# A token mixer and transformer layer: all weight chunks ahead of the token loop, half of A1 scaled from PSUM, panels eight to ten split at other places

## The chip, the cores and the metric

The kernel runs on all 8 cores of one Trainium2 chip. Each core takes 4 of the 32 sequences; nothing is exchanged between cores. The time is that of the slowest core in device microseconds (us), the median over runs. PE is TensorE, DVE VectorE, ACT ScalarE, POOL GpSimd, SP SyncE.

## The reference

A diagonal state-space layer makes 1024 channels for 128 tokens from the input W and complex powers; a class token is put in front; then comes attention with a layer norm before it and a feed-forward product with quantised weights, each added to its input.

```python
Wc = Wc * num * _reciprocal(den * Lam, EPS)
P = dt_Lambda[..., None] * pos - P_max[..., None]
K = jnp.einsum('chn,hnl->chl', Wc, jnp.exp(P))      # h = K.real
...
W_q = jnp.sum(alphas * bases.astype(x.dtype), axis=0)   # 4 x 1024 x 1024 bases of +-1
return jnp.einsum('bsi,oi->bso', x, W_q)
...
h = h + _L0_attn_ref(_layernorm(h, axis=-1), wq, wk, wv, wo)   # rope, causal mask, softmax
h = h + _L0_ffn_ref(_layernorm(h, axis=-1), bases, alphas)
```

## The kernel before

The program has two halves, `prelude` and `transformer`. In each, every engine runs its own list of instructions in order, and semaphores join them.

**Before the token loop (prelude).** An exponent 0 to 1023 is split into a sum of three parts D, C and A (8, 8 and 16 values). For each part the kernel has a magnitude `mag` (exponentials, ACT L437) and two sines (ACT L468 to L479), which are scaled with it: C1, C2 and D2 on POOL (L387, L390), A2 on POOL and A1 on DVE, each in four quarters (`scale_a2` L392, `scale_a1` L652), the first before the loop and the others at steps 1, 4 and 7 (`A_QUARTERS`). A2's phase is first made by POOL (L374), rounded by DVE (L590) and reduced by POOL (L381); ACT then takes its absolute value (L475) and the two sines (L477, L479).

**Weight chunks.** Beside this PE makes the feed-forward weights from the bases, in 8 chunks of 128 outputs: 96 matmuls of a base block with `pick` (a diagonal of alphas, made by POOL, L368) into one of two PSUM tensors `pW` (L699). ACT copies a chunk to `wfs` (`copy_weights`, L447), and SP stores two chunks at a time to `wf` in DRAM (`store_weights`). The bases come in 1 MB loads that POOL issues (`load_bases` L352), four at the start, each later one when the chunk four before it is multiplied. Six chunks are made before the loop; chunks 6 and 7 (`LATE`) are made after steps 2 and 5, in `pW[1]` alone, since the loop's own results use `pW[0]`.

**Token loop.** 16 steps of 8 channels. POOL makes two products of a step, B2 (L416) and G2 (L417); DVE makes three operations (L681, L682, L685), of which L681 and L682 have an operand in PSUM and L681's result is there; PE multiplies (L719), ACT evicts (L493), SP stores to `x_tok`. Three buffers (`DEEP`) let POOL and DVE run ahead of PE. In between ACT normalises rows that SP reloads from `x_tok` (quarter 1 after step 9), PE transposes them, and the first two weight panels are split: high part on ACT (L533, panel one after step 5, panel zero after step 9), low part on DVE (L668, before step 9) and POOL (L422).

**Attention and feed-forward (transformer).** A product in f32 is made of three matmuls of rounded high and low parts (L1311). The weights come in panels of 1 MB, 0 to 9 from the inputs and 10 to 13 from `wf`, through two staging tensors. `split` rounds a panel on ACT (L1111), `low` subtracts on DVE (L1230, panels up to 8) or on POOL (L1053, panels from 9), and a panel's load waits for the low part of the panel two before it. `schedule` writes out one list of steps that all engines walk, each taking its own kinds. Attention has 8 units of 16 head tiles; for unit u each of four quarters has scores `sc`, exponentials `ex`, transposes `t`, with `pv`, `on`, `rb` (POOL's spread of the reciprocals, L1080), `a` (PE turns the spread, L1424), `ac`, `am`, `al`, `tl` following. The table `fill` puts other work after quarter (u, j): the query products `q`, whose rotation ends on POOL (L1091, L1094), `split` and `low`, `sums` of output panels on POOL (L1069), class products `oc`, output products `o` as (panel, sequence, half), and norms (`ms`, `m`, `y`), whose power is on POOL (L1043).

```python
pe.wait_ge(roped, ROPES["q", 4 * kb + 3] + 1)          # scores of a unit
pe.wait_ge(spread, u + 1)                              # "a"
sp.wait_ge(split_low, n - 1)                           # load of panel n
need(pool, wf_ready, c - NBASE + 1)                    # load of base c
```

Of the kernel before, what the change touches and what calls it, by code (L numbers as in the profile page):

```python
# [15 lines left out]
P = 128  # L16
# [85 lines left out]
def prelude(nc, mem, io, block, scope):  # L102
# [5 lines left out]
    LATE = 6  # L108
# [11 lines left out]
    CHUNK_AFTER = {2: LATE, 5: LATE + 1}  # L120
    STORE_AFTER = {1: 2, 6: 3}
    ROWS_AFTER = {4: 0, 9: 1, 12: 2}
    A_QUARTERS = {1: 1, 4: 2, 7: 3}
    with ExitStack() as ctx:
# [109 lines left out]
        scaled = sem("p_scaled")  # L234
        a1_scaled = sem("p_a1_scaled")
# [66 lines left out]
        def _(sp):  # L302
# [19 lines left out]

            def load_quarter(q):
# [10 lines left out]
            for i in range(STEPS):  # L334
# [3 lines left out]
                if i in STORE_AFTER:  # L338
                    store_weights(STORE_AFTER[i])
# [9 lines left out]
        def _(pool):  # L349
# [25 lines left out]

            pool.wait_ge(a_round, 1)
            make_pick(range(2, CHUNKS))
            load_bases(NBASE)
# [48 lines left out]
        def _(act):  # L427
# [13 lines left out]
            def copy_weights(n):  # L441
# [5 lines left out]
                nc.scalar.activation(wfs[p % 2][:, :, P * (n % 2):P * (n % 2) + P], pW[min(n, LATE) % 2 if n < LATE else 1][:],  # L447
# [17 lines left out]
            nc.scalar.activation(D1a[:], D2, ACT.Abs).then_inc(d_abs, 1)  # L465
            act.wait_ge(c_phase, 2)
# [10 lines left out]
            nc.scalar.activation(A1[:], A1[:], ACT.Sin, scale=-TURN, bias=signs[:, 6:7]).then_inc(a_sin, 1)  # L477
            copy_weights(3)
            nc.scalar.activation(A2, A2, ACT.Sin, scale=TURN).then_inc(a_sin, 1)  # L479
            for n in range(4, LATE):  # L480
                copy_weights(n)
# [7 lines left out]
            for i in range(STEPS):  # L489
# [4 lines left out]
                if i in CHUNK_AFTER:  # L494
                    copy_weights(CHUNK_AFTER[i])
# [42 lines left out]
        def _(dve):  # L538
# [151 lines left out]
        def _(pe):  # L690
            def weights(n):
                pe.wait_ge(pick_ready, 1 if n < 2 else 2)
                pe.wait_ge(base_loaded[n % NBASE], 16 * (n // NBASE + 1))

                need(pe, wf_copied, n - 1 if n < LATE else n)
                for b in range(PER):
                    for i in range(IC):
                        for k in range(NPARTS):
                            last = nc.tensor.matmul(pW[n % 2 if n < LATE else 1][:, i, OB * b:OB * (b + 1)],  # L699
# [4 lines left out]

            for n in range(LATE):
                weights(n)
            pe.wait_ge(wf_copied, LATE - 1)
            for i in range(STEPS):
# [14 lines left out]
                if i in CHUNK_AFTER:  # L723
                    weights(CHUNK_AFTER[i])
                if i in TURN_AFTER:
                    t = TURN_AFTER.index(i)
                    pe.wait_ge(rows_ready, t + 1)
                    if t == 0:
                        pe.wait_ge(mem["const_loaded"], 48)
                        pe.wait_ge(wf_copied, CHUNKS)  # L730
# [28 lines left out]
def schedule():  # L759
# [20 lines left out]
        (2, 1): [("q", 7)], (2, 2): [("split", 8), ("oc", 0), ("sums", 8)], (2, 3): [("oc", 1)],  # L780
        (3, 0): o(0, 0, 0) + [("low", 8)], (3, 1): o(0, 0, 1), (3, 2): [("split", 9), ("oc", 2)],
        (3, 3): o(0, 0, 2) + [("low", 9), ("sums", 9)],
        (4, 0): o(0, 0, 3), (4, 1): o(1, 0, 0, 1), (4, 2): [("oc", 3)] + o(1, 0, 2) + [("ms", CLS)], (4, 3): o(1, 0, 3) + [("m", CLS)],
# [3 lines left out]
        (8, 0): y(0)[1:] + o(2, 1, 0) + [("m", 1)], (8, 1): o(2, 1, 1) + [("split", 10), ("low", 10)] + y(1)[:1],  # L787
# [722 lines left out]
```

## Time and profile before

| | |
|---|---|
| median of 3 runs | 323.22 us (322.58 to 323.3) |
| the profiled execution | 322.1 us |
| its span on the slowest core | 320.3 us (cores 316.9 to 320.3) |
| PE busy | 267.4 us, 83% |
| DVE, ACT, POOL busy | 204.5, 163.9, 157.1 us |
| mean granted clock of the cores | 0.925 to 0.946 |

The span goes from the first to the last instruction of the slowest core; 1.8 us of the time lie around it. All times inside are from the span's start. A share of busy time is an average over stages with different limits.

### The profile page before, as it was taken

What the parts mean: (1) busy time and instruction counts of PE and PEld (TensorE: products, weight loads), DVE (VectorE), ACT (ScalarE), POOL (GpSimd) and SP (SyncE); (2) the same over time, 40 slices, a digit from 0 to 9 for tenths busy, and PEclk for the clock granted to TensorE, in tenths of its full rate; (3) what the DMA queues carried; (4) which work ended last, traced back from release to release, by engine and by line L of the source; (5) the groups of instructions that cost most, each with busy time, mean ns of one, the idle gap of its engine ahead of it and who ended that gap; (6) DMA issues with size and microseconds to landing.
All of it is one profiled execution on the core that took longest, in us unless ns stands there. A gap on an engine that the chain in (4) does not pass through costs nothing.

```text
span 320.3 us, 7667 instructions; the slowest of 8 cores (316.9 to 320.3 us)
## 1 busy us (share of the span) xinstructions
PE 267.4 (83%) x3084; PEld 241.5 (75%) x3084; DVE 204.5 (64%) x371; ACT 163.9 (51%) x446; POOL 157.1 (49%) x129
## 2 busy tenths in 40 slices
PE   0447347759699999999999886999999899999996
PEld 0446347658699988997867665877977789999996
DVE  3899978789655744376958693896897575421111
ACT  3989724375816040047866894878888624210000
POOL 3659999999720475831594819110010616760000
PEclk9967757987789999999999997999999999999999
DMA  6965999664583582303023030300000030511111
GB/s 178 344 233 199 309 299 308 183 198 115 121 220 124 137 274 117 133 0 128 18 121 131 0 134 1 133 2 0 3 1 2 0 133 2 180 38 49 35 49 51
DMA packets 17203, 37.66 MB, mean 118 GB/s; under 512 B 9840, under 2 KB 12432, under 8 KB 13840
## 3 DMA queue, kind: packets, MB, share of 16 engines
q1 hardware_dynamic: 15872, 28.76, 29.3%
q0 software_dynamic: 1152, 8.39, 7.9%
q8 instruction: 25, 0.41, 0.6%
q14 instruction: 10, 0.08, 0.1%
q10 hardware_dynamic: 144, 0.02, 0.0%
HBM read 24.57 MB, written 8.40 MB: 103 GB/s over the span
## 4 chain that ended last, share of the span: by engine, by line
PE 67%; DVE 7%; POOL 7%; issue 7%; ACT 6%; DMA 4%; SPq 0%; DVEq 0%; ACTq 0%; POOLq 0%
PE pI L1311 34%; PE pS L1311 16%; PE pT L1416 4%; PE pW L719 4%; PE pO L1433 2%; DMA p_delta<-in_delta 2%; PE pS L1405 2%; ACT pr L1139 2%; POOL work L416 2%; DMA wfs<-x_tok 2%; PE pW L699 2%; POOL C L387 1%; ACT pt L1151 1%; PE pI L1345 1%; POOL work L417 1%
## 5 line engine op out<-in xcount | busy, mean ns | idle before, releaser
L1139 ACT ACTIVATE pr<-pr,top 128x128 f32<-128x128 f32 x128 | 49.5, 393 | 22.9 <-DVE top L1257 22.9
L1311 PE MATMUL pI<-w,th 128*128 128x256 f32 x208 | 40.4, 294 | 4.2 <-issue 2.9
L699 PE MATMUL pW<-pick,base 128*128 128x32 bf16 x768 | 21.2, 183 | 22.8 <-POOL pick L368 16.8
L719 PE MATMUL pW<-work 128*64 128x64 f32 x512 | 24.8, 269 | 16.3 <-DVE work L685 10.0
L699 PEld LDWEIGHTS pW<-pick,base 128*128 128x128 bf16 x768 | 20.5, 100 | 23.3 <-POOL pick L368 16.9
L1311 PEld LDWEIGHTS pI<-w,th 128*128 128x128 f32 x208 | 33.1, 196 | 6.3 <-issue 4.2
L1296 DVE TENSOR_TENSOR x<-pI,x 128x256 f32<-128x256 f32 x37 | 15.5, 420 | 34.3 <-PE pI L1311 34.1
L719 PEld LDWEIGHTS pW<-work 128*64 128x64 f32 x512 | 22.7, 181 | 18.1 <-issue 15.1
L1091 POOL TENSOR_TENSOR rs<-rs,rope 128x512 f32<-128x512 f32 x10 | 16.8, 1676 | 33.3 <-DVE rs L1205 20.8
L1151 ACT ACTIVATE pt<-pT 128x512 f32<-128x512 f32 x32 | 18.9, 591 | 22.5 <-PE pT L1416 19.2
L1311 PE MATMUL pI<-w,tl 128*128 128x256 f32 x104 | 29.9, 287 | 0.0
L1311 PE MATMUL pI<-wh,th 128*128 128x256 f32 x96 | 28.2, 294 | 0.0
L1311 PE MATMUL pI<-wh,tl 128*128 128x256 f32 x96 | 27.2, 283 | 0.0
L1311 PE MATMUL pI<-wl,th 128*128 128x256 f32 x96 | 27.1, 283 | 0.0
L1139 ACT ACTIVATION_READ_ACCUMULATOR pr<-pr,top 128x1 f32 x128 | 24.6, 192 | 0.0
L1080 POOL COPY last_tokens<-rec 128x512 f32<-128x512 f32 x8 | 6.8, 853 | 34.1 <-DVE rec L1265 34.1
L1416 PE MATMUL pT<-ident,pr 128*128 128x128 f32 x128 | 20.0, 280 | 3.7 <-ACT pt L1151 3.6
L1253 DVE TENSOR_TENSOR pr<-pS,mask 128x512 f32<-128x512 f32 x32 | 21.6, 674 | 2.1 <-PE pS L1405 2.1
L1257 DVE TENSOR_REDUCE top<-pr 128x4 f32<-128x516 f32 x32 | 22.1, 691 | 1.1
L416 POOL TENSOR_TENSOR work<-C,phase 128x512 f32<-128x512 f32 x16 | 20.7, 1296 | 1.7 <-PE pW L719 1.5
L1311 PE MATMUL pI<-th,w 128*128 128x512 f32 x64 | 20.8, 397 | 0.0
L1311 PEld LDWEIGHTS pI<-w,tl 128*128 128x128 f32 x104 | 20.4, 196 | 0.0
(243 smaller groups left out, 770.9 us busy)
## 6 DMA issues: line engine op xcount, KB each, us to landing
stage<-in_panels SPq DMA_DIRECT2D x10, 1024.0 KB, 6.0
base<-in_bases POOLq DMA_DIRECT2D x8, 1024.0 KB, 9.0
wf<-wfs SPq DMA_DIRECT2D x4, 1024.0 KB, 6.5
stage<-wf SPq DMA_DIRECT2D x4, 1024.0 KB, 5.2
x<-x_tok SPq DMA_DIRECT2D x4, 512.0 KB, 10.8
out_tokens<-x SPq DMA_DIRECT2D x16, 128.0 KB, 1.9
x_tok<-xk SPq DMA_DIRECT2D x10, 128.0 KB, 3.8
wfs<-x_tok SPq DMA_DIRECT2D x2, 512.0 KB, 4.8
```

Of the source, the lines that this page charges most:

```text
L416: G_.tensor_tensor(b_view(B2[i % DEEP]), *b_product(C2, D2, i), ALU.mult).then_inc(b2_ready, 1)
L699: last = nc.tensor.matmul(pW[n % 2 if n < LATE else 1][:, i, OB * b:OB * (b + 1)], base[n % NBASE][:, b, P * i:P * (i + 1)], pick[:, NPART ...
L719: last = nc.tensor.matmul(pK[i % 2][64 * r:64 * r + NB * NA, q * NBT:(q + 1) * NBT], G[u][:, h * NB * NA:(h + 1) * NB * NA], b[u][:, h * N ...
L1080: nc.gpsimd.tensor_copy(recb.rearrange("p (m j d) -> p m j d", m=4, j=4), rec[u % 2][:].rearrange("p (j m) -> p m j", m=4).unsqueeze(3) .b ...
L1091: nc.gpsimd.tensor_tensor(both(rs[r % 2][:]), both(rs[r % 2][:]), sin, ALU.mult).then_inc(sin_done, 1)
L1139: last = nc.scalar.activation(v, v, ACT.Exp, scale=-1.0, bias=top[par][:, 4 * j + m:4 * j + m + 1], accum_out=sums[par][:, 4 * j + m:4 * j ...
L1151: nc.scalar.activation(pt[j][:], pT[:], ACT.Copy).then_inc(pt_copied, 1)
L1253: V_.tensor_tensor(v, four(pS[j]), mask[:].unsqueeze(1).broadcast_to([P, 4, T]), ALU.add).then_inc(masked, 1)
L1257: V_.tensor_reduce(tops(top[par], j), with_zero(pr[par], j), AX.X, ALU.min).then_inc(top_ready, 1)
L1296: V_.tensor_tensor(res, bank[:, 0:PW], res, ALU.add).then_inc(item_taken, 1)
L1311: last = nc.tensor.matmul(out, lhs(a, i), rhs(b, i), start=(i == blocks.start and k == 0), stop=(i == blocks.stop - 1 and k == 2))
L1416: last = nc.tensor.transpose(pT[:, m * T:(m + 1) * T], pr[u % 2][:, c:c + T], ident[:])
```

## The change

The six kinds of edits: PE makes all eight chunks before the loop, in both PSUM tensors, and ACT's copies and SP's stores move with them; the picks of chunks 2 to 7 are made in two pieces; the base loads 4 to 7 are issued before POOL's reduction of A2; A's sines are taken as a first quarter and the other three; the upper half of A1 is copied to `pW[1]` (`a_lifted`) and DVE's last two scalings read it there; in attention steps of `fill` are moved.

```diff
-    LATE = 6
-    CHUNK_AFTER = {2: LATE, 5: LATE + 1}
-    STORE_AFTER = {1: 2, 6: 3}
...
+            store_weights(2)
+            store_weights(3)
...
+            load_bases(NBASE)
+            load_bases(NBASE + 1)
             pool.wait_ge(a_round, 1)
-            make_pick(range(2, CHUNKS))
-            load_bases(NBASE)
+            make_pick(range(2, 4))
+            make_pick(range(4, CHUNKS))
+            load_bases(NBASE + 2)
+            load_bases(NBASE + 3)
 
             pool.wait_ge(c_phase, 2)
             G_.tensor_tensor(A2, A2, whole[:, 0:SZ["A"]], ALU.subtract).then_inc(a_reduced, 1)
-            load_bases(NBASE + 1)
...
                 G_.tensor_tensor(t[:], t[:], mpart("C"), ALU.mult).then_inc(scaled, 1)
-                load_bases(NBASE + 2 + k)
...
+                if quarter == 1:
+                    pool.wait_ge(a_sin, 4)
...
             nc.scalar.activation(D1a[:], D2, ACT.Abs).then_inc(d_abs, 1)
+            copy_weights(2)
+            copy_weights(3)
             act.wait_ge(c_phase, 2)
...
-            copy_weights(2)
+            copy_weights(4)
             act.wait_ge(a_reduced, 1)
             nc.scalar.activation(A1[:], A2, ACT.Abs).then_inc(a_abs, 1)
+            copy_weights(5)
             act.wait_ge(a_abs, 1)
...
+            for quarters in (range(0, 1), range(1, A_CUTS)):
+                a_sines(A1, 0, quarters)
+                a_sines(A2, 1, quarters)
+            copy_weights(6)
+            copy_weights(7)
+            act.wait_ge(a_sin, 4)
+            act.wait_ge(wf_copied, CHUNKS)
+            nc.scalar.activation(flat[1], A1[:, SZ["A"] // 2:SZ["A"]], ACT.Copy).then_inc(a_lifted, 1)
...
             def scale_a1(quarter):
-                v = a_cut(A1[:], quarter)
-                V.tensor_tensor(v, v, a_cut(mpart("A"), quarter), ALU.mult).then_inc(a1_scaled, 1)
+                v = source = a_cut(A1[:], quarter)
+                if quarter == 1:
+                    dve.wait_ge(a_sin, 3)
+                elif quarter > 1:
+                    dve.wait_ge(a_lifted, 1)
+                    source = flat[1][:, SZ["A"] // A_CUTS * (quarter - 2):SZ["A"] // A_CUTS * (quarter - 1)]
+                V.tensor_tensor(v, source, a_cut(mpart("A"), quarter), ALU.mult).then_inc(a1_scaled, 1)
...
-            for n in range(LATE):
+            for n in range(CHUNKS):
                 weights(n)
-            pe.wait_ge(wf_copied, LATE - 1)
+            pe.wait_ge(wf_copied, CHUNKS - 1)
...
-                if i in CHUNK_AFTER:
-                    weights(CHUNK_AFTER[i])
...
-        (2, 1): [("q", 7)], (2, 2): [("split", 8), ("oc", 0), ("sums", 8)], (2, 3): [("oc", 1)],
+        (2, 0): [("oc", 0), ("split", 8)], (2, 1): [("q", 7), ("sums", 8)], (2, 2): [("low", 8), ("split", 9)], (2, 3): [("oc", 1)],
...
-        (8, 0): y(0)[1:] + o(2, 1, 0) + [("m", 1)], (8, 1): o(2, 1, 1) + [("split", 10), ("low", 10)] + y(1)[:1],
+        (8, 0): y(0)[1:] + o(2, 1, 0) + [("m", 1)], (8, 1): o(2, 1, 1) + y(1)[:1],
```

POOL before the loop, before the change (the base tensors are numbered; L368 makes picks, L387 scales C):

```order
L374 TENSOR_TENSOR phase<-turns,eshift 128x2048
L368 TENSOR_TENSOR pick<-p_deltab,alpha_part 128x2304
L355 DMA base0<-in_bases 128x4096
L381 TENSOR_TENSOR phase<-phase,work 128x2048
L355 DMA base1<-in_bases 128x4096
L387 TENSOR_TENSOR C1<-C1,mag 128x1024
L355 DMA base2<-in_bases 128x4096
L387 TENSOR_TENSOR C2<-C2,mag 128x1024
L355 DMA base3<-in_bases 128x4096
L390 TENSOR_TENSOR phase<-phase,mag 128x1024
```

and with it:

```order
L373 TENSOR_TENSOR phase<-turns,eshift 128x2048
L354 DMA base0<-in_bases 128x4096
L354 DMA base1<-in_bases 128x4096
L367 TENSOR_TENSOR pick<-p_deltab,alpha_part 128x768
L367 TENSOR_TENSOR pick<-p_deltab,alpha_part 128x1536
L354 DMA base2<-in_bases 128x4096
L354 DMA base3<-in_bases 128x4096
L384 TENSOR_TENSOR phase<-phase,work 128x2048
L389 TENSOR_TENSOR C1<-C1,mag 128x1024
```

All four loads now stand ahead of the reduction of A2 (`phase<-phase,work`), and none between the scalings.

DVE in attention from unit 2's last score to unit 3's second (`QT` and `rs` are the last query's rotation, L1230 is `low`, `x` an output product), before:

```order
L1265 RECIPROCAL rec1<-ecls1 128x16
L1204 TENSOR_TENSOR QT<-pI0,rope 128x512
L1205 STREAM_SHUFFLE rs1<-pI0 128x512
L1301 TENSOR_TENSOR xc<-pI1,xc 32x256
L1241 SCALAR_TENSOR_TENSOR tl<-ob,vcol,th 128x4x128
L1301 TENSOR_TENSOR xc<-pI0,xc 32x256
...
L1296 TENSOR_TENSOR x<-pI1,x 128x256
L1230 TENSOR_TENSOR w1<-stage0,w1 128x2048
L1269 TENSOR_TENSOR ob<-pO,ob 128x512
```

and with the change:

```order
L1284 RECIPROCAL rec1<-ecls1 128x16
L1223 TENSOR_TENSOR QT<-pI1,rope 128x512
L1224 STREAM_SHUFFLE rs1<-pI1 128x512
L1249 TENSOR_TENSOR w1<-stage0,w1 128x2048
L1260 SCALAR_TENSOR_TENSOR tl<-ob,vcol,th 128x4x128
L1320 TENSOR_TENSOR xc<-pI0,xc 32x256
...
L1315 TENSOR_TENSOR x<-pI1,x 128x256
L1288 TENSOR_TENSOR ob<-pO,ob 128x512
```

The subtraction for panel eight has moved from unit 3's first output product to right behind the last query's shuffle.

POOL in the same place (`wsum0` are panel eight's sums, `w0` panel nine's low part, the COPY a spread of reciprocals), before:

```order
L1094 TENSOR_TENSOR QT<-QT,rs1 128x512
L1069 TENSOR_TENSOR wsum0<-stage0 128x512
L1069 TENSOR_TENSOR wsum0<-wsum0,stage0 128x512 x2
L1080 COPY last_tokens<-rec0 128x512
L1053 TENSOR_TENSOR w0<-stage1,w0 128x512 x4
```

and with the change:

```order
L1113 TENSOR_TENSOR QT<-QT,rs1 128x512
L1088 TENSOR_TENSOR wsum0<-stage0 128x512
L1088 TENSOR_TENSOR wsum0<-wsum0,stage0 128x512 x2
L1072 TENSOR_TENSOR w0<-stage1,w0 128x512 x4
L1099 COPY last_tokens<-rec0 128x512
```

Panel nine's low part now stands ahead of the spread of unit 2.

## Rows read from the trace of the kernel before

**Rows 1.** The page's chain that ended last, by engine

```profile
PE 67%; DVE 7%; POOL 7%; issue 7%; ACT 6%; DMA 4%; SPq 0%; DVEq 0%; ACTq 0%; POOLq 0%
```

**Rows 2.** Timeline, 0 to 60 us: start, duration, engine, instruction [idle before, releaser]

```profile
10.59 1.47 POOL L368 TENSOR_TENSOR pick<-p_deltab,alpha_part 128x768 bf16<-128x768 bf16 x1 [6.99 <-DVE alpha_part L568]
12.03 3.67 POOL L374 TENSOR_TENSOR phase<-turns,eshift 128x2048 f32<-128x2048 f32 x1
12.12 5.17 PE L699 MATMUL pW<-pick,base 128*128 128x32 bf16 x192 [12.12 <-POOL pick L368]
24.23 2.38 ACT L468 ACTIVATE C<-C,small 128x1024 f32<-128x1024 f32 x2 [1.47 <-DVE C L600]
24.28 4.54 POOL L381 TENSOR_TENSOR phase<-phase,work 128x2048 f32<-128x2048 f32 x1 [1.82 <-DVE C L600]
28.79 0.57 POOL L355 DMA_DIRECT2D base<-in_bases  x1
31.33 2.00 ACT L477 ACTIVATE A<-A,small 128x2048 f32<-128x2048 f32 x1
35.24 2.38 POOL L390 TENSOR_TENSOR phase<-phase,mag 128x1024 f32<-128x1024 f32 x1
35.94 2.14 ACT L447 ACTIVATE wfs<-pW 128x1024 f32<-128x1024 f32 x2
```

**Rows 3.** The tile base: its eight loads, from issue to landing

```profile
DMA to landing us min/median/max: 5.1/9.0/16.8
```

**Rows 4.** Timeline of the token loop, 39 to 82 us

```profile
50.02 0.88 DVE L654 TENSOR_TENSOR A<-A,mag 128x512 f32<-128x512 f32 x1
50.31 1.51 POOL L416 TENSOR_TENSOR work<-C,phase 128x512 f32<-128x512 f32 x1
56.18 1.07 POOL L416 TENSOR_TENSOR work<-C,phase 128x512 f32<-128x512 f32 x1 [0.77 <-PE pW L719]
66.09 2.93 DVE L668 TENSOR_TENSOR w<-stage,w 128x2048 fp32r<-128x2048 f32 x1 [1.27 <-ACT w L533]
74.02 2.05 SPq L99 DMA_DIRECT2D wfs<-x_tok  x1
79.79 1.06 ACT L507 ACTIVATE D1a<-wfs 128x1024 f32<-128x1024 f32 x1 [2.30 <-DMA wfs<-x_tok]
```

**Rows 5.** Windows, the token loop: length, busy us (count) of each engine, PEclk, DMA share, GB/s

```profile
39.01:81.69 42.68, 28.29 (x657) 26.40 (x657) 35.63 (x54) 20.28 (x42) 41.14 (x37) 0.76 0.72 212
```

**Rows 6.** Timeline of attention, parts of 115 to 200 us

```profile
115.91 2.27 DVE L1230 TENSOR_TENSOR wl<-stage,wh 128x2048 fp32r<-128x2048 f32 x1
116.09 3.24 POOL L1091 TENSOR_TENSOR rs<-rs,rope 128x512 f32<-128x512 f32 x1 [2.14 <-DVE rs L1205]
...
175.87 1.27 POOL L1091 TENSOR_TENSOR rs<-rs,rope 128x512 f32<-128x512 f32 x1 [1.53 <-DVE rs L1205]
178.54 1.17 PE L1405 MATMUL pS<-KT,QT 32*128 32x128 f32 x32 [0.71 <-POOL QT L1094]
188.40 0.60 PE L1424 MATMUL pO<-ident,last_tokens 128*128 128x128 f32 x4
191.22 4.96 POOL L1053 TENSOR_TENSOR w<-stage,w 128x512 fp32r<-128x512 f32 x4 [3.62 <-ACT w L1111]
196.28 0.76 PE L1311 MATMUL pI<-w,th 128*128 128x256 f32 x2 [2.90 <-issue]
```

**Rows 7.** Windows, the stretch behind the wait for panel nine

```profile
196.28:199.90 3.62, 3.62 (x18) 3.62 (x19) 0.69 (x2) 0.00 (x0) 3.46 (x3) 0.54 0.00 0
```

**Rows 8.** Timeline of attention's end, 251 to 262 us

```profile
251.40 5.46 POOL L1053 TENSOR_TENSOR after_queries<-stage,after_queries 128x512 fp32r<-128x512 f32 x4 [1.60 <-ACT after_queries L1111]
252.58 0.66 PE L1345 MATMUL pI<-ident,xn 128*128 128x128 f32 x4 [1.43 <-DVE tl L1244]
257.84 0.55 POOL L1043 TENSOR_TENSOR rstd<-mv,minus_half 128x1 f32<-128x1 f32 x1 [0.98 <-DVE mv L1182]
260.88 0.60 PE L1345 MATMUL pI<-ident,xn 128*128 128x128 f32 x4
```

More of the change, by code:

```diff
@@ L234, in prelude @@
         scaled = sem("p_scaled")
+        a_lifted = sem("p_a_lifted")
         a1_scaled = sem("p_a1_scaled")
@@ L472, in _, with a_sines @@
             nc.scalar.activation(D2, D2, ACT.Sin, scale=TURN).then_inc(d_sin, 1)
-            copy_weights(2)
+            copy_weights(4)
             act.wait_ge(a_reduced, 1)
             nc.scalar.activation(A1[:], A2, ACT.Abs).then_inc(a_abs, 1)
+            copy_weights(5)
             act.wait_ge(a_abs, 1)
[L477 to L481, printed above, removed]
+            def a_sines(t, which, quarters):
+                v = t[:, SZ["A"] // A_CUTS * quarters.start:SZ["A"] // A_CUTS * quarters.stop]
+                if which == 0:
+                    nc.scalar.activation(v, v, ACT.Sin, scale=-TURN, bias=signs[:, 6:7]).then_inc(a_sin, 1)
+                else:
+                    nc.scalar.activation(v, v, ACT.Sin, scale=TURN).then_inc(a_sin, 1)
+            for quarters in (range(0, 1), range(1, A_CUTS)):
[6 more added lines that the diff above has]
+            nc.scalar.activation(flat[1], A1[:, SZ["A"] // 2:SZ["A"]], ACT.Copy).then_inc(a_lifted, 1)
             def high_parts(t):
@@ L691, in weights @@
             def weights(n):
-                pe.wait_ge(pick_ready, 1 if n < 2 else 2)
+                pe.wait_ge(pick_ready, 1 if n < 2 else 2 if n < 4 else 3)
                 pe.wait_ge(base_loaded[n % NBASE], 16 * (n // NBASE + 1))
-                need(pe, wf_copied, n - 1 if n < LATE else n)
+                need(pe, wf_copied, n - 1)
                 for b in range(PER):
@@ L698, in weights @@
                         for k in range(NPARTS):
-                            last = nc.tensor.matmul(pW[n % 2 if n < LATE else 1][:, i, OB * b:OB * (b + 1)],
+                            last = nc.tensor.matmul(pW[n % 2][:, i, OB * b:OB * (b + 1)],
                                                     base[n % NBASE][:, b, P * i:P * (i + 1)],
@@ L728, in _ @@
                     if t == 0:
+                        pe.wait_ge(a1_scaled, A_CUTS)
                         pe.wait_ge(mem["const_loaded"], 48)
@@ L779, in schedule @@
         (1, 0): [("split", 6)], (1, 1): [("low", 6), ("q", 5)], (1, 2): [("split", 7), ("sums", 7), ("q", 6)], (1, 3): [("low", 7)],
-        (2, 1): [("q", 7)], (2, 2): [("split", 8), ("oc", 0), ("sums", 8)], (2, 3): [("oc", 1)],
-        (3, 0): o(0, 0, 0) + [("low", 8)], (3, 1): o(0, 0, 1), (3, 2): [("split", 9), ("oc", 2)],
-        (3, 3): o(0, 0, 2) + [("low", 9), ("sums", 9)],
-        (4, 0): o(0, 0, 3), (4, 1): o(1, 0, 0, 1), (4, 2): [("oc", 3)] + o(1, 0, 2) + [("ms", CLS)], (4, 3): o(1, 0, 3) + [("m", CLS)],
+        (2, 0): [("oc", 0), ("split", 8)], (2, 1): [("q", 7), ("sums", 8)], (2, 2): [("low", 8), ("split", 9)], (2, 3): [("oc", 1)],
+        (3, 0): o(0, 0, 0) + [("low", 9)], (3, 1): o(0, 0, 1) + [("sums", 9)], (3, 2): [("oc", 2)],
+        (3, 3): o(0, 0, 2),
+        (4, 0): o(1, 0, 0), (4, 1): o(1, 0, 1) + o(0, 0, 3), (4, 2): [("oc", 3)] + o(1, 0, 2) + [("ms", CLS)], (4, 3): o(1, 0, 3) + [("m", CLS)],
         (5, 0): y(CLS)[:1] + o(2, 0, 0), (5, 1): o(2, 0, 1), (5, 2): y(CLS)[1:] + o(2, 0, 2), (5, 3): o(2, 0, 3),
@@ L786, in schedule @@
         (7, 0): o(1, 1, 0) + [("m", 0)], (7, 1): o(1, 1, 1), (7, 2): o(1, 1, 2) + y(0)[:1], (7, 3): o(1, 1, 3) + [("ms", 1)],
-        (8, 0): y(0)[1:] + o(2, 1, 0) + [("m", 1)], (8, 1): o(2, 1, 1) + [("split", 10), ("low", 10)] + y(1)[:1],
-        (8, 2): o(2, 1, 2) + y(1)[1:], (8, 3): o(2, 1, 3) + [("ms", 2)] + o(3, 0, 0),
+        (8, 0): y(0)[1:] + o(2, 1, 0) + [("m", 1)], (8, 1): o(2, 1, 1) + y(1)[:1],
+        (8, 2): o(2, 1, 2) + y(1)[1:] + [("split", 10), ("low", 10)], (8, 3): o(2, 1, 3) + [("ms", 2)] + o(3, 0, 0),
     }
```

6 lines of the change are left out of this document (1 added, 5 removed).

## The prediction

> **What bounds the kernel now.** I read the chain of waits first [rows 1]: PE holds 67% of it, DVE and POOL 7% each. What is not PE lies in three places, and the change touches all three. The rest is dense matmul and can only shift.
>
> The first place is the start. From 24.28 us the chain is POOL: the subtraction on A2 (4.54 us), the scalings of C1 and C2, that of D2 from 35.24. A base load is issued ahead of each of these three scalings, 0.57 us of POOL each [rows 2].
>
> The second is the token loop, 39.01 to 81.69 us. POOL is busy 41.14 of 42.68 us, PE 28.29 [rows 5]: POOL sets the pace. A product of POOL takes 1.07 us, but 1.51 us beside DVE's scaling of an A1 quarter (0.88 us, both operands in SBUF) [rows 4]. POOL waits twice for PE, 0.77 us each time (the row of one is shown), when the matmuls of chunks six and seven have made PE late. DVE waits 1.27 us at 66.09 for panel one's high part, since ScalarE had stood waiting for chunk seven. Behind this hangs the reload of 512 KB of token rows, issued at 74.02 after step 9's store; ScalarE waits 2.30 us for it, to 79.79 [rows 4].
>
> The third is attention. PE waits 0.71 us for the last query's rotation on POOL, and 2.90 us until 196.28, when POOL's low part of panel nine (191.22, 4.96 us) has ended [rows 6]. PE then runs 3.62 us at a granted clock of 0.54, nearly its lower level of 1.2 GHz [rows 7]. Later it waits 1.43 us until 252.58, behind panel ten's high part on ScalarE, which ended just before POOL's low part began at 251.40 [rows 8].
>
> **Part one, up to the loop.** Chunks 0 and 1 end at 12.12 + 5.17 = 17.29 us. POOL's product for A ends at 15.7. So load 4 is issued at about 15.8, and load 5, which waits for chunk 1, at 17.3; POOL is free at 17.9. A pick of 768 columns (1.47 us) now suffices for chunks 2 and 3, which run from 19.5 to 24.8, 2.6 us each [rows 2]. Load 7 waits for chunk 3, so POOL begins the subtraction at 25.4 instead of 24.28, 1.1 us late. It gets back three issues, 1.7 us. C1 starts at about 29.9, D2 at 34.8, the first product at 38.6: with something lost in starts, **-0.4 us**. Moving the issues is worth little, since the last of them still stands in front of the subtraction.
>
> ScalarE must keep up. Six copies (two took 2.14 us) now stand among the sines. From chunk 3's end at 24.8: copy 3 to 25.8, the sines of C (2.38 us) to 28.2, those of D, of the same length together, to 30.5, copy 4 to 31.5, absolute value of A (2.0 us) to 33.5, copy 5 to 34.5, a quarter of both sines to 35.7 [rows 2]. POOL wants that at 37.2: hidden, with 1.5 us of cover. The other quarters, copies 6 and 7 and the lift end near 41.7, when the first products are being multiplied. Beyond its cover every microsecond of ScalarE moves the loop by one.
>
> The trace's eight base issues show no long one: the one printed took 0.57 us [rows 2]. The SBUF page of the Trainium skill (section "SBUF: two separate sides") speaks against this part of the change: descriptors of a DMA issued from GpSimd are held up while VectorE runs a two-port operation. By that rule load 5, issued beside DVE's long rounding of A, would come late, and if it waits for that operation's end the -0.4 us would be nearly gone; nothing in the sum uses this.
>
> **Part two, the loop.** Lifting half of A1 lets two of the three A1 scalings inside the loop read one operand from PSUM. The other DVE operations of a step read PSUM too and leave POOL at 1.07 us, so two products drop from 1.51: **-0.9 us** (0 if the lift frees nothing). With chunks 6 and 7 gone from the loop, POOL's two waits go: **-1.5 us**. PE's 28.29 us held two chunks of 2.6; the 23.1 left are 1.4 us a step, against over 2.1 of POOL. DVE would be at panel one's subtraction 0.4 + 0.9 + 0.8 = 2.1 us earlier than 64.8 and finds the high part ready: 62.7 instead of 66.09, 3.4 us. The row load follows it and I take **-0.2 us** beyond POOL's 2.8 for that. Together -3.0. Ends: -0.5, if a transfer or ScalarE holds the loop's end, and -4 us.
>
> **Part three, panels eight and nine.** DVE's low part of panel eight now comes right behind the last query's shuffle. The POOL rotation of that query starts there too, at 175.87. The same pair met at 115.91: beside DVE's 2.27 us a rotation took 3.24 us, where it takes 1.27 alone [rows 6]. So the scores of unit 3 start near 180.7 instead of 178.54: **+2.1 us**. POOL then has the sums of panel eight (three operations of 1.3 us) to 184.6, low nine to 189.6, and only then the spread of unit 2, to 190.2. PE would reach the turn that needs it at 188.9 at full clock, or near 190.3 if the 2.9 us of idling before the scores halve its clock. Either way it goes on at 190.3, not at 188.40: 1.9 us late. Low nine is then ready. The old wait of 2.90 us and what the lower clock cost behind it (3.62 us for what full clock does in 1.95: 1.7 us) are gone. Net 1.9 - 2.9 - 1.7 = -2.7; with a little for new small waits, **-2.6 us**. The stall moves ahead of the scores, and ahead of the spread. Ends: 0 and -4.4.
>
> **Part four, panel ten.** The 1.43 us go, but the high part now starts behind the second transpose's copy, at 252.2, and ends at 254.2; POOL's low ten (5.46 us) ends at 259.6. The rsqrt of the next norm waits behind it in POOL's stream: 259.6 instead of 257.84. The norm's transposes came at 260.88 and could have come 1.4 us sooner; now they start at 261.2 [rows 8]. DVE stands in this norm too, with the unit's last division queued behind it. **+0.3 us**; ends -1.4 and +1.
>
> Sum: -3.0 - 2.6 + 0.3 = -5.3. The profiled execution took 322.1 us (its span 320.3), so it would take 316.8. The runs shown have a median of 323.2, 1.1 above; against it the forecast is **317.9 us**. Less than 0.2% (0.65 us) can hardly be told from no change.
>
> **Rivals.**
> - *Attention gives nothing.* The late rotation and low nine ahead of the spread cost as much as the old wait, the lower clock twice. For it: 2.9 us of waiting were followed by it once. Against: the second wait absorbs the slow stretch. -3.0 + 0.3 = -2.7: 320.5 us. Chance 0.18.
> - *More is gained.* POOL gets in ahead of DVE at 175.9, so that DVE waits and not PE, and panel ten's wait goes whole. -3.0 - 3.7 - 1.4 = -8.1: 315.1 us. Chance 0.15.
> - *The loop keeps its length*, as the row reload and ScalarE hold its end. For it: the 2.30 us at 79.79. Against: the reload itself hangs on DVE. -0.5 - 2.6 + 0.3 = -2.8: 320.4 us. Chance 0.08.
> - *Slower: a late base in ScalarE's order.* Copy 4 now stands before all of A's sines. If base 4 lands L after 15.8, A2's first quarter is ready at 15.8 + L + 2.6 (chunk) + 4.0 (two copies, absolute value) + 1.2 (sines) = 23.6 + L. POOL wants it at 37.2, so it costs L - 13.6. Landing took 5.1 to 16.8 us, median 9.0 [rows 3]. At 16.8 it costs 3.2, still not slower; it decides at L = 19.6. At 21 it costs 7.4 and the time is 325.3 us. For it: loads 4 and 5 queue behind four others. Against: none took so long. Chance 0.06.
> - *It doesn't do what it says*: each gain is met by another wait, 323 us. Chance 0.03.
>
> **How the numbers follow.** The forecast has 0.50. The range 314.4 to 321.6 holds it with its ends, the two cases near 320.5, and most of the large gain; the slower case, the null and the far end of the large gain stay out. Faster by over 0.2%: 0.50 + 0.15 + 0.18 and half of 0.08 = 0.87; slower 0.08, with some of the last two cases; the same 0.05.
>
> **What would show it.** The subtraction on A2 at about 25.4, the first product at 38.6; A1's last two scalings near 0.7 us; no wait of POOL for PE; PE's dense part 3.0 us sooner. In attention a rotation of 3.2 us, PE waiting nearly 3 us before unit 3's scores, then a wait for the spread, none for panel nine. Near 260 a wait for the norm, none near 252. It would be wrong if PE waited under 1 us before unit 3's scores, if ScalarE waited for a chunk before A's sines, or if the dense part came less than 1.5 us sooner.

## The result and the profile after it

The change made the kernel slower: 326.61 us median of 4 runs (325.98 to 327.22) against 323.26 of 4 runs of the kernel before (322.58 to 324.08). The ratio is 1.011, 95% interval 1.0083 to 1.0136. The forecast was 317.9 us. The profiled execution's span is 324.3 us, on core 5.

I take the three parts of the program from the profiled executions as means over all eight cores, since single cores differ by up to 4 us. The marks are POOL's first product of the loop and PE's first matmul of the dense part (L1311 before, L1330 now).

| us, mean of 8 cores | before | after | change | forecast |
|---|---|---|---|---|
| start to the loop's first product | 39.6 | 43.6 | +4.0 | -0.4 |
| from there to the dense part | 47.8 | 49.1 | +1.3 | -2.6 |
| from there to the end | 231.6 | 229.9 | -1.7 | -2.3 |

The chain of waits of the changed kernel, by engine, against [rows 1]:

```profile
PE 63%; POOL 18%; issue 7%; DVE 4%; ACT 4%; DMA 3%; SPq 0%; DVEq 0%; POOLq 0%; ACTq 0%
```

POOL has gone from 7% to 18% of the chain: the dense part has not grown, the prelude has. Two places of its timeline say why. The first, on core 5, is ahead of the loop (start, duration, engine, line, what, and in brackets the idle time before it and who ended it):

```profile
24.84 0.56 PE L719 MATMUL pW<-pick,base 128*128 128x32 bf16 x15
29.68 3.56 PE L719 MATMUL pW<-pick,base 128*128 128x32 bf16 x128 [4.29 <-issue]
```

```profile
24.15 0.60 POOL L354 DMA_DIRECT2D base<-in_bases  x1 [0.36 <-PE pW L719]
31.16 0.54 POOL L354 DMA_DIRECT2D base<-in_bases  x1 [6.41 <-PE pW L719]
31.71 4.58 POOL L384 TENSOR_TENSOR phase<-phase,work 128x2048 f32<-128x2048 f32 x1
44.63 1.32 POOL L419 TENSOR_TENSOR work<-C,phase 128x512 f32<-128x512 f32 x1 [0.17 <-POOL phase L397]
```

PE starts chunks 2 and 3 at 21.1 and stops for 4.29 us behind their 154th matmul, in the middle of chunk 3, waiting for nothing that the profile names. Base load 7 waits for that chunk, so it is issued at 31.16, and the subtraction on A2 that stands behind it starts at 31.71, not at 25.4. ScalarE stands before the copy of the same chunk for 5.33 us, with C's sines behind it. The first product comes at 44.63; before it was at 39.01 [rows 5].

The second place is in the loop, POOL and DVE of core 5:

```profile
67.91 1.06 POOL L419 TENSOR_TENSOR work<-C,phase 128x512 f32<-128x512 f32 x1
68.65 7.55 DVE L688 TENSOR_TENSOR w<-stage,w 128x2048 fp32r<-128x2048 f32 x1
68.94 1.04 POOL L420 TENSOR_TENSOR work<-U,phase 128x512 f32<-128x512 f32 x1
...
73.01 1.04 POOL L420 TENSOR_TENSOR work<-U,phase 128x512 f32<-128x512 f32 x1
74.02 2.59 POOL L409 TENSOR_TENSOR p_rstd<-p_var,minus_half 128x1 f32<-128x1 f32 x1
80.31 1.07 POOL L419 TENSOR_TENSOR work<-C,phase 128x512 f32<-128x512 f32 x1 [3.70 <-PE pW L739]
81.20 0.39 SPq L99 DMA_DIRECT2D wfs<-x_tok  x1
```

DVE's subtraction for panel one took 2.93 us [rows 4]. Now it takes 7.55 to 7.56 us on every core. POOL's five products behind its start take the 1.04 to 1.06 us that they take alone: DVE does not get on until POOL's row of products ends. POOL is by then as far ahead as its three buffers let it, waits 3.70 us for PE, and the row reload is issued at 81.20, where it was at 74.02 [rows 4]. Of these 7.2 us 5.6 are the later start of the loop on this core (44.63 against 39.01).

### The profile page after: what moved, and what is told of

It reads as the page before. It is cut to its first block, busy times and chain, and to the rows that moved or that the text cites. A ratio compares the mean times of both kernels' runs of the same rounds, so it can differ in the third digit from the quotient of the medians.

```text
span 324.3 us, 7674 instructions; the slowest of 8 cores (319.4 to 324.3 us)
## 1 busy us (share of the span) xinstructions
PE 268.6 (83%) x3084; PEld 241.4 (74%) x3084; DVE 210.5 (65%) x371; ACT 165.3 (51%) x449; POOL 158.0 (49%) x130
## 4 chain that ended last, share of the span: by engine, by line
PE 63%; POOL 18%; issue 7%; DVE 4%; ACT 4%; DMA 3%; SPq 0%; DVEq 0%; POOLq 0%; ACTq 0%
PE pI L1330 32%; PE pS L1330 15%; POOL work L419 5%; POOL work L420 4%; PE pT L1435 4%; PE pW L719 3%; DMA p_delta<-in_delta 3%; PE pS L1424 3%; PE pO L1452 2%; ACT pr L1158 2%; POOL after_queries L1072 2%; POOL phase L397 2%; POOL C L389 1%; PE pI L1364 1%; POOL rs L1110 1%
## 5 line engine op out<-in xcount | busy, mean ns | idle before, releaser
L1330 PE MATMUL pI<-w,th 128*128 128x256 f32 x208 | 39.2, 288 | 1.3 <-DVE x L1315 1.2
L739 PE MATMUL pW<-work 128*64 128x64 f32 x512 | 26.2, 280 | 15.6 <-DVE work L705 10.4
L739 PEld LDWEIGHTS pW<-work 128*64 128x64 f32 x512 | 24.1, 190 | 17.6 <-DVE work L702 8.8
L1110 POOL TENSOR_TENSOR rs<-rs,rope 128x512 f32<-128x512 f32 x10 | 18.7, 1874 | 31.8 <-DVE rs L1224 20.4
L1330 PEld LDWEIGHTS pI<-w,th 128*128 128x128 f32 x208 | 32.3, 191 | 2.5 <-DVE x L1315 1.5
L1330 PE MATMUL pI<-w,tl 128*128 128x256 f32 x104 | 29.4, 282 | 0.0
L1330 PE MATMUL pI<-wh,th 128*128 128x256 f32 x96 | 28.3, 295 | 0.0
L1330 PE MATMUL pI<-wh,tl 128*128 128x256 f32 x96 | 27.2, 283 | 0.0
L1330 PE MATMUL pI<-wl,th 128*128 128x256 f32 x96 | 27.1, 283 | 0.0
L1330 PEld LDWEIGHTS pI<-wh,th 128*128 128x128 f32 x96 | 18.3, 191 | 4.0 <-issue 4.0
L1330 PE MATMUL pI<-th,w 128*128 128x512 f32 x64 | 20.8, 396 | 0.0
L1330 PEld LDWEIGHTS pI<-w,tl 128*128 128x128 f32 x104 | 19.9, 191 | 0.0
```

The source lines that it names most:

```text
L739: last = nc.tensor.matmul(pK[i % 2][64 * r:64 * r + NB * NA, q * NBT:(q + 1) * NBT], G[u][:, h * NB * NA:(h + 1) * NB * NA], b[u][:, h * N ...
L1110: nc.gpsimd.tensor_tensor(both(rs[r % 2][:]), both(rs[r % 2][:]), sin, ALU.mult).then_inc(sin_done, 1)
L1330: last = nc.tensor.matmul(out, lhs(a, i), rhs(b, i), start=(i == blocks.start and k == 0), stop=(i == blocks.stop - 1 and k == 2))
```

## The experiments

Each ratio is against the kernel before, measured in the same batch, with its 95% interval. "First stop" is PE's idle time behind matmul 154 of the second pair of chunks.

**1 and 2. The table of attention alone, and the prelude alone.** In `new_fill` the kernel before has the new `fill`; in `old_fill` the changed kernel has the old one.

> The kernel before with the changed table of attention alone; prelude as before. Theory (attention gained what was forecast, the prelude lost it all): in the two traces the stretch from the first dense matmul of the prelude to the end is 2.4 us shorter after the change, so this kernel takes 323.3 - 2.4 = 320.9 us, 0.993 of the time before. Rival (the gain in attention is no gain but the later start of everything, a transfer or a lower clock that fell otherwise because of the prelude): 323.3 or more, ratio 1.000. Trace, by the theory: the last query's rotation on POOL 3.2 us instead of 1.27, PE waiting about 3 us before unit 3's scores, no wait of PE for panel nine at 196.

> The changed kernel with the table of attention of before, so the new prelude alone. Theory (the new prelude costs about 5 us, the new table gives back 2.4): 326.6 + 2.4 = 329.0 us, 1.018 of the time before. Rival (the table is what costs): 323 us or less.

`new_fill`: 322.08 us, ratio 0.9966 (0.9939 to 0.9993). `old_fill`: 327.9 us, 1.0144 (1.011 to 1.0179). The table gains 1.1 and 1.3 us, half of what was expected, and the prelude loses 4.7. The sign of both was as expected. The interval of `old_fill` overlaps with that of the changed kernel (1.0083 to 1.0136), so the second of the two gains alone would not be told from none.

**3. POOL waits for DVE's subtraction** (`port_for_low`).

```diff
                 norm_parts(i)
+                if i == 10:
+                    pool.wait_ge(key_low, 1)
```

> The changed kernel, in which POOL waits after step 10's product pair until DVE's low part of panel one has ended. Theory B (POOL, which no longer waits for PE, runs its products back to back and keeps DVE from the port they share: 7.55 us for a subtraction that took 2.28 to 3.05 before, and the row reload issued at 81.20 instead of 74.02): the subtraction takes 3.5 us or less, POOL loses 1 to 3 us at step 10 that it later lost to PE anyway (3.70 us), the rows are reloaded 3 to 4 us sooner, and the time is 2 to 4 us less than the changed kernel's, 322.6 to 324.6. Rival A alone (all of the loss is made before the loop; DVE's late subtraction is hidden behind ScalarE and POOL): the subtraction is short but the time stays within 0.7 us of 326.6, or POOL's wait makes it 1 us longer.

322.14 us, ratio 0.9964 (0.9947 to 0.9981): 4.5 us less than the changed kernel, from one added wait. DVE's subtraction takes 3.48 us on all cores. This is theory B (the "port" is its name for what POOL and DVE cannot use at once), and it is larger than I had put it.

**4. The waits for chunk 3 moved** (`waits_moved`).

```diff
-            load_bases(NBASE + 2)
-            load_bases(NBASE + 3)
             pool.wait_ge(c_phase, 2)
             G_.tensor_tensor(A2, A2, whole[:, 0:SZ["A"]], ALU.subtract).then_inc(a_reduced, 1)
+            load_bases(NBASE + 2)
+            load_bases(NBASE + 3)
...
             copy_weights(2)
-            copy_weights(3)
...
+            copy_weights(3)
             copy_weights(4)
```

> The changed kernel; base loads 6 and 7 stand behind POOL's subtraction on A2, and the copy of chunk 3 behind the sines of C. PE still makes all eight chunks before the loop. Theory A (PE stops for 2.8 to 4.5 us in the middle of chunk 3, and POOL and ScalarE pass this on only because a wait for chunk 3 stands in front of the subtraction and of the sines): PE stops as before, but the subtraction begins near 25 instead of 31.71, the first product near 39 to 40 instead of 44.63, and the time is 3.5 to 5 us less than the changed kernel's, 321.6 to 323.1. Rival (the late first product comes from ScalarE's longer order, six copies ahead of A's sines, or from the late landing of bases 6 and 7): the first product stays past 43 and the time within 1 us of 326.6. Rival B (the loop's end is set by DVE's subtraction against POOL, not by its start): the loop starts sooner and the dense part by less than half of that.

326.25 us, 1.0081 (1.0054 to 1.0108). The subtraction starts at 25.6 and the first product at 39.7 on the mean of the cores, as theory A says, and nothing is gained: the loop is now 52.0 us long. On core 0 PE goes on as follows.

```profile
28.82 6.42 PE L719 MATMUL pW<-pick,base 128*128 128x32 bf16 x230 [2.65 <-issue]
38.11 0.78 PE L719 MATMUL pW<-pick,base 128*128 128x32 bf16 x25 [2.87 <-issue]
42.95 2.08 PE L719 MATMUL pW<-pick,base 128*128 128x32 bf16 x71 [4.06 <-issue]
```

The last chunk ends at 51.4, POOL has filled its buffers and waits 4.80 us for PE. Theory A was half of it: PE's idle time in the chunks comes to 10.9 us a core here (9.7 in the changed kernel, 0.5 before), and it delays the loop by one way or another. But 2.6 us of it come from the edit itself: loads 6 and 7 are issued later, and PE waits for them at the first matmul of chunks 6 and 7. The 2.87 us above are such a wait, though the row says "issue": it ends at 38.11, and base load 6 landed at 38.02. So this kernel does not show what the sooner start alone is worth. Rival B's part is there too, at 7.1 to 7.6 us.

**5 and 6. Where the stops come from.** `early_loads` is the kernel before with loads 4 and 5 behind the product for A; `loads_later` is the changed kernel with these two behind the picks.

> The kernel before, in which base loads 4 and 5 are issued right behind POOL's product for A, as in the changed kernel, and nothing else. Theory A1 (PE's stops in the chunks come when the DMA engines are full: 367 GB/s from 15 to 20 us and 415 from 20 to 25 in the changed kernel, 223 and 264 before): the stop behind 154 matmuls of the second pair of chunks, 0 to 1.05 us in the kernel before, is now 2 us or more on most cores, though PE does nothing else than before; the sines of C do not wait for a chunk here, so the loop starts within 0.7 us of before, and the time is 0.997 to 1.004 of before. Rival A2 (the stops come from PE's own rate: in the changed kernel six chunks follow one another without a pause): no stop over 1.1 us.

> The changed kernel, in which base loads 4 and 5 stand behind the two picks instead of ahead of them. Theory A1 (full DMA engines): PE's first stop falls from 2.8 to 4.5 us to 1 us or less, POOL's subtraction starts at 26 to 28 us instead of 28.7 to 31.7; chunk 4 waits for its base. DVE's subtraction against POOL stays at 7.55 us. Time 0 to 3 us less than the changed kernel's, 323.5 to 326.6. Rival A2 (PE's own rate): the first stop is as long as before.

`early_loads`: 323.4 us, 1.0003 (0.9972 to 1.0033). With 406 to 423 GB/s from 20 to 25 us on the eight cores, the first stop is 0.83 to 1.88 us on all eight cores, where before five of eight had none and the longest was 1.05. On five cores that is beyond the rival's bound of 1.1, on none does it reach the 2 us of the theory. The changed kernel stops there for 2.78 to 4.53 us at 390 to 426 GB/s, so the rate of this stretch alone does not set the length. `loads_later`: 325.82 us, 1.0072 (1.0037 to 1.0108). The first stop is 0 to 1.98 us, so the loads move it. PE's idle time in the chunks stays at 10.0 us a core, and the last chunk ends at 47.5 instead of 47.0. But it is not the same idle time: 3.5 us of it stand at the first matmul of chunk 4 or 6, as on core 7,

```profile
29.13 2.56 PE L719 MATMUL pW<-pick,base 128*128 128x32 bf16 x90 [4.59 <-issue]
```

where base load 4 landed at 29.04. All ten waits of this kind in this kernel end 0.09 us behind the landing of the chunk's base: they are waits for a base that was asked for late, as was expected. The stops inside the chunks fell from 9.7 to 6.5 us a core. So less traffic did relieve PE, and the late bases took the gain back.

**7. A quarter of the data** (`small_bases`), with the wait of experiment 3.

```diff
-                pool.dma_start(base[c % NBASE][:], io["bases"][:, PER * c:PER * (c + 1)]).then_inc(
+                few = PER if c < NBASE else PER // 4
+                pool.dma_start(base[c % NBASE][:, 0:few], io["bases"][:, PER * c:PER * c + few]).then_inc(
```

> The changed kernel with POOL's wait at step 10, whose base loads 4 to 7 bring a quarter of their data (256 instead of 1024 KB; the feed-forward weights of chunks 4 to 7 are then made in part of old bases, so the output is not the reference's). PE's, ScalarE's and POOL's instructions are all as before. Theory A1 (PE's stops come when the DMA engines are full): the first stop falls from 2.8 to 4.5 us to under 0.5, and the sum of all stops in the chunks from about 10 us to under 3; the last chunk ends near 38 to 40 instead of 44.7 to 49.7; the subtraction on A2 starts near 25.5 and POOL's first product of the loop near 39, as was predicted for the change; the time is 3 to 4.5 us under that of the same kernel with whole loads: 317.5 to 319. Rival A2 (PE's own rate): stops and times as before, 322.

320.63 us, 0.9903 (0.9864 to 0.9941), 1.5 us under `port_for_low` (2.0 by the ratios). This kernel leaves out three quarters of bases 4 to 7, so its output is not the reference's. The stops fall from 9.6 to 4.2 us a core and the last chunk ends at 41.2 instead of 46.5, with PE's instructions unchanged: it is the traffic, and not PE's own rate. But 4.2 us remain, and time and loop start (40.5) fall short of what was expected. The wf stores and constants were still moved.

**8. DVE's subtraction in four** (`low_in_four`).

```diff
+                    for c in range(4):
+                        s = slice(512 * c, 512 * c + 512)
```

> The changed kernel, in which DVE's subtraction for panel one is cut into four of 512 columns; POOL waits for nothing new. Theory B1 (the port goes from one engine to the other between instructions, and one long DVE instruction loses it each time that POOL has the next one ready): DVE gets in between POOL's products, as the scalings of A1 do (0.88 us beside a product of 1.51), the four take 3.5 to 4.5 us together, three or four of POOL's products take 1.5 instead of 1.06 us, and the time is 322 to 323.5 us, near that of the kernel in which POOL waits (322.1). Rival B2 (POOL keeps the port for as long as it has work, whatever the length of DVE's instruction): the four take 7 us or more together and the time stays at 326.6.

327.16 us, 1.0106 (1.0033 to 1.018). B1 falls. The four instructions of core 6, as a group (duration in ns: least, median, most):

```profile
L690 DVE TENSOR_TENSOR w<-stage,w x4: 677/679/5953, 68.2 to 75.2; 128x512 fp32r<-128x512 f32 x4
```

The first piece waits 5.3 us, the other three take 0.68 each. The length of DVE's instruction is not what keeps it out.

**9. POOL waits for itself** (`own_wait`).

```diff
+                if i == 10:
+                    pool.wait_ge(g2_ready, i)
                 G_.tensor_tensor(b_view(B2[i % DEEP]), *b_product(C2, D2, i), ALU.mult).then_inc(b2_ready, 1)
+                if i in (9, 10):
+                    pool.wait_ge(b2_ready, i + 1)
```

> The changed kernel; POOL waits for its own last product before each of the next three products (G2 of step 9, B2 and G2 of step 10), and for nothing of DVE. Theory B3 (DVE gets the port only in a gap of POOL's stream; products that follow one another 1.02 us apart leave none, 0.2 us is enough): DVE's subtraction takes 2.6 to 3.5 us instead of 7.55, one product of POOL about 3.1 us, and the time is 321.0 to 322.5 us, no more than in the kernel where POOL waits for DVE (322.1). Rival B2 (POOL keeps the port until it has run out of work altogether): 7.5 us as before, time 326 to 327.

321.09 us, 0.9936 (0.9909 to 0.9964): faster than both kernels. Core 2:

```profile
67.98 1.06 POOL L421 TENSOR_TENSOR work<-C,phase 128x512 f32<-128x512 f32 x1
68.72 2.47 DVE L692 TENSOR_TENSOR w<-stage,w 128x2048 fp32r<-128x2048 f32 x1
69.12 2.99 POOL L424 TENSOR_TENSOR work<-U,phase 128x512 f32<-128x512 f32 x1
```

The next product starts 0.08 us behind the end of the one before it, where elsewhere it starts 0.03 to 0.04 ahead of that end. That much lets DVE in, on all eight cores. The loop is 44.0 us, 3.8 less than before.

**10. Without the lift** (`no_lift`), with the wait of experiment 3.

```diff
                 elif quarter > 1:
                     dve.wait_ge(a_lifted, 1)
-                    source = flat[1][:, SZ["A"] // A_CUTS * (quarter - 2):SZ["A"] // A_CUTS * (quarter - 1)]
```

> The changed kernel with POOL's wait for DVE's subtraction at step 10 (322.1 us) and without the lift: ScalarE still copies the upper half of A1, but DVE scales A1's last two quarters from SBUF. By the prediction's term for the lift: two products of 1.51 instead of 1.06 us, 0.9 us slower, 323.0. By what the cores of the kernel before show at step 7 (4.95 us for this scaling on six of eight cores, 2.91 on one, 0.87 on one): a scaling of 3 to 5 us at step 7 on most cores, during which POOL runs ahead and then waits; 1 to 3 us slower, 323 to 325. If the lift is worth nothing: 322.1.

326.7 us, 1.0094 (1.0061 to 1.0127): 4.2 us more by the ratios than with the lift, not 0.9, and more than either expectation. The scaling at step 7 takes 7.0 us on all cores. But not all of the 4.2 us are the lift's. DVE now comes to panel one's subtraction late, and POOL, which waits for that subtraction in this kernel, stands idle for 6.60 us ahead of step 10's products; with the lift it was 2.23, both on all cores. What the lift is worth without that wait was not measured.

**11 and 12. What is left**, both on top of `own_wait`: in `own_low_later` the table has `(2, 2): [("split", 9)], (2, 3): [("low", 8), ("oc", 1)]`, in `own_loads` base loads 4 and 5 stand behind the picks. Before them, `port_loads` had these loads with the wait of experiment 3.

> The changed kernel with both: base loads 4 and 5 behind the picks, and POOL waits behind step 10's products until DVE's subtraction for panel one has ended. If the two causes (PE's stops before the loop, the port in the loop) add up, the loop starts 1 to 3 us sooner than in the kernel with the wait alone (322.1 us) and the time is 319.5 to 321.5 us. Rival (PE's last chunks set when the loop can go on, whenever POOL starts it): PE's first product of the loop is no sooner than 47 us and the time within 0.7 us of 322.1, or worse.

> The changed kernel with POOL's own waits at steps 9 and 10 (321.1 us on another chip), and DVE's subtraction for panel eight a quarter later, ahead of the third class product of unit 2 instead of right behind the last query's shuffle. Theory C (in attention the new table gained only 1.1 to 1.6 us since DVE's subtraction keeps POOL from the last query's rotation, 3.22 us instead of 1.27, PE then waits 3.15 us for it on all eight cores, and on four of them the clock falls behind that wait, so that PE reaches the transposes 9.8 us after the scores instead of 8.2): the rotation takes 1.3 us, PE's wait for it falls below 1.3 us, and the stretch from the first dense matmul to the end, 230.5 us on the mean of the cores, is 1 to 2.5 us shorter; the time is 0.5 to 2 us under own_wait's, 319.1 to 320.6 by its ratio. Rival (the subtraction then delays DVE's rescaled rows, low panel nine or the output products behind it by as much, and the old wait at panel nine is back): rotation short, the stretch within 0.7 us of 230.5.

> The changed kernel with POOL's own waits at steps 9 and 10, and base loads 4 and 5 behind the picks. With POOL's wait for DVE in place of its own waits the later loads gave 0.9955 of before against 0.9964. If PE's last chunk (44 to 50 us with either order of the loads) sets when the loop can go on, the time is within 0.7 us of own_wait's, 0.9936 of before; if POOL's start of the loop sets it, the loop starts up to 2 us sooner and the time is 0.5 to 1.5 us less.

`port_loads`: 321.6 us, 0.9955 (0.9928 to 0.9983). `own_low_later`: 320.22 us, 0.9912 (0.9884 to 0.994). `own_loads`: 320.58 us, 0.9907 (0.9875 to 0.994). The intervals of all three overlap with those of the kernels that they start from, so none is told from them. The time of `own_low_later` lies where theory C put it, but the rows do not bear the theory out, as core 1 shows:

```profile
176.63 1.17 PE L1428 MATMUL pS<-KT,QT 32*128 32x128 f32 x32 [0.89 <-POOL QT L1117]
185.69 0.63 PE L1439 MATMUL pT<-ident,pr 128*128 128x128 f32 x4 [0.88 <-ACT pt L1174]
188.46 1.11 PE L1447 MATMUL pO<-ident,last_tokens 128*128 128x128 f32 x4 [2.14 <-POOL last_tokens L1103]
```

PE's wait for the rotation falls from 3.15 to 0.89 us, and the wait for the spread rises from 0.6 (on the cores that had one) to 2.14. The stretch to the end is 230.2 us instead of 230.5. The delay has moved: the rotation is back at 1.28 us, but DVE's subtraction now runs beside POOL's three sums of panel eight, which take 6.3 us on core 1 instead of 3.9, and low nine and the spread stand behind them.

## Why the prediction was wrong

**It failed in two steps, one in part one and one in part two.** Attention had the right sign and order, with a term of the sum too large.

*Part one.* The step that failed is "chunks 2 and 3, which run from 19.5 to 24.8, 2.6 us each". It took the chunk's rate from a kernel whose DMA engines were less busy: 264 GB/s from 20 to 25 us on core 6, against 415 now.

```profile
20.00:25.00 5.00, 3.86 (x146) 3.84 (x147) 4.89 (x7) 4.94 (x7) 4.40 (x3) 0.79 1.07 415
25.00:30.00 5.00, 0.71 (x27) 0.63 (x24) 4.79 (x13) 0.56 (x1) 0.00 (x0) 0.50 0.92 320
```

(Windows of core 5 after the change: PE, weight loads, DVE, ScalarE and POOL busy, granted clock, share of the DMA engines, GB/s.) The price is 4.0 us at the loop's start against -0.4. Three other things in the prediction can be read here. Load 5 cost nothing: its issue took 0.54 us, and no chunk on any core waited for a base. But it was not issued beside DVE's rounding of A as the prediction had it: on core 5 the rounding ran from 17.90 to 19.12 and the issue started at 19.05, and the other cores show the same order, so the rule that the prediction quotes was not put to the test. The cover of ScalarE, given as 1.5 us, was the wrong worry: it lost 5.33 us in front of a chunk, "if ScalarE waited for a chunk before A's sines" was named as a sign of failure, but no rival was priced for it. And a sooner start alone need not help: experiment 4 gave it back without a gain, since PE's last chunk, at 47.0 on the mean in the changed kernel and 48.6 there, holds the loop as well. That kernel had base waits of its own, so the worth of the start stays open. The stops decide, and waits hand them on.

*Part two.* The step is "finds the high part ready: 62.7 instead of 66.09, 3.4 us", which kept DVE's 2.93 us. It rested on "no wait of POOL for PE" as a pure gain of 1.5 us. Those waits were what let DVE in. The trace of before could have told this, on a core whose rows the prediction does not use. DVE and POOL of core 0 before the change, at step 7:

```profile
59.93 4.95 DVE L654 TENSOR_TENSOR A<-A,mag 128x512 f32<-128x512 f32 x1
60.22 1.06 POOL L416 TENSOR_TENSOR work<-C,phase 128x512 f32<-128x512 f32 x1
61.25 1.04 POOL L417 TENSOR_TENSOR work<-U,phase 128x512 f32<-128x512 f32 x1
62.26 1.06 POOL L416 TENSOR_TENSOR work<-C,phase 128x512 f32<-128x512 f32 x1
63.29 1.04 POOL L417 TENSOR_TENSOR work<-U,phase 128x512 f32<-128x512 f32 x1
64.98 1.07 POOL L416 TENSOR_TENSOR work<-C,phase 128x512 f32<-128x512 f32 x1 [0.65 <-PE pW L719]
```

This scaling took 4.95 us on six cores, 2.91 on one and 0.87 on one, core 6, the slowest, whose rows I had argued from. It ended when POOL ran out of buffers and waited for PE. On core 6 POOL had waited 0.77 us for PE at 56.18, close ahead of this step [rows 4], and DVE got in at once. So the lift took away more than the forecast's two half microseconds: the scaling takes 0.69 us on all cores. How much more in time is open, since experiment 10 holds a wait of its own. And the same trouble came to the next operation with two operands in SBUF, four times as long. With that mended the loop gains 3.8 us, more than the 2.6 that I had forecast.

*Part three.* The path was nearly as written: the last query's rotation 3.22 us, PE waiting 3.15 us on every core for it, the spread behind low nine, no wait for panel nine. The wait for the spread is 0.6 us, and on four cores only. Core 5:

```profile
186.13 1.61 PE L1424 MATMUL pS<-KT,QT 32*128 32x128 f32 x32 [3.15 <-POOL QT L1113]
195.91 0.63 PE L1435 MATMUL pT<-ident,pr 128*128 128x128 f32 x4 [0.56 <-ACT pt L1170]
```

The term "what the lower clock cost behind it: 1.7 us" was the mis-sized one. Behind the old wait the first product took 0.76 us on core 6 [rows 6] and on two other cores, and 0.47 to 0.48 on the other five: those had never paid it whole. Behind the new wait four cores (1, 3, 5 and 6) come to the transposes 9.8 to 11.0 us after the scores, and the other four 8.2. I had let the second wait swallow that slow stretch; it does not. So the clock gave nothing net, and the -2.3 of parts three and four together came to -1.1 to -1.7. That lies between the forecast and the rival "attention gives nothing", whose reason this was.

*Part four.* On core 5 PE has no wait in the turns where 1.43 us stood [rows 8], and the norm's power waits behind POOL's low ten (258.04, 5.03 us) to 263.03, as written. What this part cost or gave by itself was not measured.

*The numbers.* The range, 314.4 to 321.6, did not hold 326.6. The slower rival was in the right part of the program and had the wrong mechanism: a base that lands late. One of the two real ones could have been priced from rows: 5 us for DVE from core 0 of the kernel before. The stops stood there in kind on cores 1, 5 and 7 (0.6 to 1.05 us), but not in their later size.

What the sum comes to: POOL's row in front of DVE's subtraction costs 5.5 us (experiment 9), the stops at least 1.5 (experiment 7), and attention gained 1.2 less than forecast: 8.2 of the 8.7 us between forecast and result. The three come from different kernels and need not add up.

*Left open.* Why the clock falls on some cores and not on others behind the same wait is not explained. Nor is why DVE gets in at some borders between POOL's instructions without a gap and not at others; the last section gives the pattern.

## What to carry to other kernels

A wait that one engine loses can be what lets another engine in; before removing it, list what the second engine does there with two operands in SBUF, and give the stream a gap on purpose where that is due. Read a duration on all cores before using it: one that has two values is a warning, and the slowest core need not be the one that shows it. Put no wait for a crowded engine in front of work that does not need it, but count on it that the delay itself remains.

## What the runs showed of the hardware

**A long row of GpSimd instructions without a gap keeps VectorE out.** With products 1.02 us apart, a VectorE operation on two SBUF operands waited through up to six of them (a scaling of 0.69 us took 0.87, 2.91, 4.95 or 7.0 us, the subtraction of 2.28 us took 7.55), and four short ones waited as long as one long one. Operations with an operand in PSUM kept their 0.67 to 0.70 us beside the same products. What went with the difference is how long the row already was. Over all cores and all kernels of this study, in the prelude and the loop (of experiment 8 the first piece alone), where at most nine GpSimd instructions had run without idle time ahead of the one that VectorE met, VectorE waited 0.9 us at most (301 cases). Where it was fifteen or more, it waited 1.2 to 6.3 us, until the row of products ended (93 cases). Only the gap of experiment 9, there and in the two kernels built on it, let it in behind so long a row, after 0.2 us (22 cases). No case lies between nine and fifteen. This is what the traces show, not a cause.

By the Trainium skill ("SBUF — State Buffer", section "Who interferes with whom"), a VectorE instruction with two SBUF inputs contends with a GpSimd instruction that reads SBUF. The trace agrees: 4.95 us from SBUF, 0.69 with the operand in PSUM. By the same page (section "SBUF: two separate sides"), whoever starts first gets the shared pair for the whole instruction. Had the wait ended with the instruction, it would have been 1.06 us at most; in experiment 8 it lasted for the row of them, 5.3 us.

**PE stops at even distances when the DMA engines are busy, and goes on behind a packet of its instruction queue.** In the second pair of chunks and behind it the stops stand behind matmuls 154, 282, 410 and 536 or so, each 126 to 128 matmuls (with their weight loads some 256 instructions) after the last, in the kernels of this study that make eight chunks ahead of the loop. In the 4.29 us of core 5's first stop the queues moved this, and in the 5.4 us ahead of it no packet of an instruction queue:

```profile
q0 software_dynamic: 132, 0.97, 59.7%
q1 hardware_dynamic: 65, 0.40, 31.9%
q8 instruction: 1, 0.02, 1.5%
q14 instruction: 1, 0.01, 0.5%
```

(Packets, MB, share of 16 engines.) The packet of q8 is one of 16 KB and starts at 27.06; PE goes on at 29.68, 2.6 us later. The same holds for this core's stop of 4.06 us (packet at 39.48, PE at 42.06) and for that of 2.34 us (packet at 45.56, just ahead of the stop, PE at 47.97). Over all cores and kernels of this study there are 377 stops inside a chunk, and each ends 2.2 to 3.6 us behind the start of such a packet, 2.5 us in the median. So PE waits for what this packet brings, which by its kind are instructions. That the packet comes late because other transfers are in its way fits experiments 5 to 7 (9.6 us of stops a core against 4.2 with a quarter of the base data), but was not shown by itself.
